# A spherical convolution block in float32: the forward transform with a scaled DFT table held stationary, waves turned by DMA, and four weight slots in the mixing

## The diff under test

The order of the operands in the forward DFT is turned round. ScalarE copies the transposed latitudes to SBUF unscaled, half a batch at a time. GpSimd makes, for each batch, eight copies of the DFT table scaled by the rows' 1/std (`scaled_table`), and these are the stationary operand (64 columns each): one matmul per latitude, alternating between the two column halves of the array. The waves come out with components and half-batches on the partitions; they are parked in DRAM and read back turned (latitudes on the partitions) by DMA. The Legendre sums then run as 64-row matmuls, alternating between real and imaginary row halves, 64 per sample. The spectra of all eight samples stay in SBUF (`x_spec`), so the mixing loads none. The passes of a sample are pipelined over batches: transposes of batch n, DFT of batch n - 3, and Legendre sums of an earlier sample in one round; row variances and scales are taken for two batches at once. The mixing has four weight slots, loads whole chunks four ahead, and the loads of the first three chunks are spread over samples 1 and 7. The reload of the first sample's x is issued when the fourth-last chunk has been multiplied, the last chunk is loaded whole, and the inverse Legendre table is loaded near the end of the mixing.

```diff
@@ -19,16 +19,15 @@
 CHUNKS = MODES // 2
 WEIGHTS = (MODES + 1) * 2 * C
 TERMS = MODES + 1
-LEG_WIDTH = (MODES - 1) * 2 * TERMS + 128
-ROWS = 2 * TERMS
 PAIRS = B // 2
 BATCH = 8
+HALF = BATCH // 2
 BATCHES = LAT // BATCH
-REGIONS = 3
-WAVES = C // 8
-POLES = CHUNKS // 2
-GROUPS = WAVES + POLES
-STATS = (3, 3, 3, 3, 4)
+TOTAL = B * BATCHES
+LAG = 3
+STATS = (2, 3, 3, 2, 3, 3)
+SLOTS = 4
+PIECES = ((0, 8), (8, 16), (16, 24), (24, TERMS))
 STEP = 1024
 STEPS = PIX // STEP
 TILES = STEP // 128
...
+        wt = [arena[:, s * WEIGHTS:(s + 1) * WEIGHTS].rearrange("p (t r o) -> p t r o", t=TERMS, r=2)
+              for s in range(SLOTS)]
+
+
+        xa = [arena[:, (1 + h) * WEIGHTS:(1 + h) * WEIGHTS + PIX] for h in range(2)]
+        at = 3 * WEIGHTS
+        zh = [arena[:, at:at + COMP * C // 2].rearrange("p (k c) -> p k c", c=C),
+              extra[:, COMP * C // 2:COMP * C].rearrange("p (k c) -> p k c", c=C)]
+        at += COMP * C // 2
+        dft_s = [arena[:, at + s * BATCH * COMP:at + (s + 1) * BATCH * COMP].rearrange("p (l k) -> p l k", k=COMP)
+                 for s in range(2)]
+        at += 2 * BATCH * COMP
+        zf = [arena[:, at + s * HALF * C:at + (s + 1) * HALF * C] for s in range(2)]
+        assert at + 2 * HALF * C <= SLOTS * WEIGHTS
+        u = [extra[:, s * BATCH * C:(s + 1) * BATCH * C].rearrange("p (l c) -> p l c", c=C) for s in range(4)]
+        c_leg = extra[:, COMP * C:COMP * C + CHUNKS * TERMS].rearrange("p (j t) -> p j t", t=TERMS)
+
+
...
+            def load_quarter(s, h, k):
+                sp.dma_start(xa[h][:, k * LOAD:(k + 1) * LOAD],
+                             xv[s, :, k * LOAD:(k + 1) * LOAD]).then_inc(s_xl[h][k], 16)
+
+            def load_piece(j, s, k):
+                t0, t1 = PIECES[k]
+                sp.dma_start(wt[s][:, t0:t1, :, :], w_spec[j, :, t0:t1, :, :]).then_inc(s_wl[s], 16)
+
+            def load_weights(j, s):
+                sp.dma_start(wt[s], w_spec[j, :, :, :, :]).then_inc(s_wl[s], 64)
+
+            def park_waves(p, h, r):
+
+                m = (2 * p + h) * BATCHES + r - LAG
+                k = (r - LAG) % BATCHES
+                sp.wait_ge(s_de, m + 1)
+                sp.dma_start(scratch[h if r >= LAG else 1 - h].rearrange("(p k q) -> p k q", k=BATCHES, q=HALF * C)
+                             [:, k, :], zf[(r - LAG) % 2]).then_inc(s_fo[(r - LAG) % 2], 16)
+
+            def turn_waves(p, h):
+
+                for e in range(2):
+                    sp.wait_ge(s_fo[e], 64 * (2 * p + h))
+                src = scratch[1 - h].rearrange("(p l c) -> p l c", p=128, c=C)
+                for half in range(2):
+                    for r in range(2):
+                        for e in range(2):
+                            k = 64 * e + 32 * r + 16 * half
+                            to = 64 * r + 32 * e
+                            sp.dma_start(zh[1 - h][to:to + 32, 16 * half:16 * half + 16, :],
+                                         src[k:k + 16, :, :].rearrange("k l c -> l k c")).then_inc(s_zh[half], 16)
 
             for tile, src in first_loads:
                 sp.dma_start(tile[:, :], src).then_inc(s_first, 16)
-            for h in range(2):
-                load_sample(h, h, True)
+            for k in range(LOADS):
+                load_quarter(0, 0, k)
             for tile, src in const_loads:
                 sp.dma_start(tile[:, :], src).then_inc(s_const, 16)
-            for h in range(2):
...
+            def forward(p, h, on):
+                s = 2 * p + h
+                for r in range(BATCHES):
+                    if r == LAG and on(-1, True):
+                        turn_waves(p, h)
+                    if on(r - LAG):
+                        park_waves(p, h, r)
+                    if r % 2 == 0 and on(r - 1):
+                        if r and on(2, True):
+                            sp.wait_ge(s_tb, s * BATCHES + r)
+                            load_quarter(s + 2, h, r // 2 - 1)
+                        elif r == 0 and on(1, True):
+                            sp.wait_ge(s_tb, s * BATCHES)
+                            load_quarter(s + 1, 1 - h, LOADS - 1)
+                    if isinstance(s, int):
+                        if s == 1 and r % 2:
+                            load_piece(0, 0, r // 2)
+                        if s == B - 1 and 1 <= r <= 4:
+                            if r == 1:
+                                sp.wait_ge(s_tb, (B - 1) * BATCHES)
+                            load_piece(1, 1, r - 1)
+                        if s == B - 1 and r >= 5:
+                            sp.wait_ge(s_tb, (B - 1) * BATCHES + 2 * (r - 5) + 2)
+                            load_piece(2, 2, r - 5)
+                        if s == B and r == 0:
+                            sp.wait_ge(s_tb, TOTAL)
+                            load_piece(2, 2, 3)
+
+            over_samples(sp, forward)
 
...
                                  spec_y[b + B * r, j0:j1, :, :].rearrange("j t o -> t j o")).then_inc(done, 16)
 
+            sp.wait_ge(s_dft, TOTAL)
+            sp.wait_ge(s_xe, 2 * B - 2)
+            load_weights(3, 3)
+            sp.wait_ge(s_xe, 2 * B)
+            for j in range(SLOTS):
+                sp.wait_ge(s_mix, j + 1)
+                load_weights(j + SLOTS, j)
+                store_chunk(j, j % 2)
+            with sp.Fori(1, CHUNKS // SLOTS - 1) as jj:
+                for e in range(SLOTS):
+                    j = SLOTS * jj + e
+                    sp.wait_ge(s_mix, j + 1)
+                    load_weights(j + SLOTS, e)
+                    store_chunk(j, e % 2)
+            j = CHUNKS - SLOTS
             sp.dma_start(inv_p, inv_legendre).then_inc(s_ip, 16)
...
+            sp.wait_ge(s_mix, j + 1)
             for k in range(LOADS):
                 sp.dma_start(xb[:, k * LOAD:(k + 1) * LOAD], xv[0, :, k * LOAD:(k + 1) * LOAD]).then_inc(s_xb[k], 16)
...
+            def scaled_table(m, a, r):
+
+                e, pair = r % 2, (r // 2 - 1) % 2
+                if e == 0:
+                    pool.wait_ge(s_lr, a + 1)
+                if not (isinstance(m, int) and m < 2):
+                    pool.wait_ge(s_dft, m - 1)
+                scale = ln_r[pair][:, BATCH * e:BATCH * e + BATCH]
+                nc.gpsimd.tensor_tensor(dft_s[e], c_dft[:, :].unsqueeze(1).broadcast_to([128, BATCH, COMP]),
+                                        scale.unsqueeze(2).broadcast_to([128, BATCH, COMP]), ALU.mult)\
+                    .then_inc(s_tab, 1)
+
+            def forward(p, h, on):
                 s = 2 * p + h
                 for r in range(BATCHES):
+                    a = s * (BATCHES // 2) + r // 2 - 1
+                    if r % 2 == 0 and on(r - 2):
+                        row_variance(a, (r // 2 - 1) % 2)
+                    if on(r + 1):
+                        if r < BATCHES - 1:
+                            group_norm(h, r + 1)
+                        else:
+                            pool.wait_ge(s_gab, s + 2)
+                            pool.sem_inc(s_turn_p, 1)
+                            group_norm(1 - h, 0)
+                    if on(r - 2):
+                        scaled_table(s * BATCHES + r - 2, a, r)
+
+            pool.wait_ge(s_gab, 1)
+            group_norm(0, 0)
+            pool.wait_ge(s_const, CONST)
             over_samples(pool, forward)
...
+            def longitudes(m, k):
+
+                pe.wait_ge(s_tab, m + 1)
+                pe.wait_ge(s_ua, m + 1)
+                if not (isinstance(m, int) and m < 2):
+                    pe.wait_ge(s_de, m - 1)
+                for q in range(HALF):
+                    for e in range(2):
+                        lat = HALF * e + q
+                        ins = nc.tensor.matmul(banks(4 + k % 2, 1)[COMP * e:COMP * e + COMP, q * C:(q + 1) * C],
+                                               dft_s[k % 2][:, lat, :], u[k % 4][:, lat, :], start=True, stop=True)
                 ins.then_inc(s_dft, 1)
 
...
+            def latitudes(y, h, i):
+
+                half = i // 4
+                if i % 4 == 0:
+                    if half or not (isinstance(y, int) and y == 0):
+                        pe.wait_ge(s_xe, 2 * y + half)
+                    pe.wait_ge(s_zh[half], 64 * y + 64)
+                for j in (2 * i, 2 * i + 1):
+                    for sel, (_, t0, terms) in enumerate(chunk_orders(j)):
+                        for r in range(2):
+                            rows = slice(64 * r, 64 * r + 64)
+                            at = (j % 8) * TERMS + t0
+                            ins = nc.tensor.matmul(banks(6 + r, 1)[:, at:at + terms], zh[h][rows, 2 * j + sel, :],
+                                                   c_leg[rows, j, t0:t0 + terms], start=True, stop=True)
+                if i % 4 == 3:
+                    ins.then_inc(s_leg, 1)
+
+            def forward(p, h, on):
                 s = 2 * p + h
                 for r in range(BATCHES):
...
             def product(j, e, slot, loaded, first, real=0):
 
```

(102 more changed lines are left out.)

368 lines of the change are left out of this document (116 added, 252 removed).

## The computation

```python
import jax, jax.numpy as jnp
# B=8, C=WIDTH=128, NLAT=64, NLON=128, HIDDEN=64, MH=MW=32, float32
def _sht(x):
    xf = jnp.fft.rfft(x, axis=-1) * jnp.asarray(2.0 * np.pi / NLON, x.dtype)
    return jnp.einsum('bckm,mlk->bclm', xf, jnp.asarray(_PCT_FWD))
def _isht(f):
    xk = jnp.einsum('bclm,mlk->bckm', f, jnp.asarray(_PCT))
    return jnp.fft.irfft(xk, n=NLON, axis=-1, norm='forward')
def _L0_conv_ref(x, ...):
    y = _ln_ch(x, ln1_g, ln1_b)                  # layer norm over the 128 channels
    xf = _sht(y)
    w = w_spec_r + 1j * w_spec_i                 # 128 x 128 x 32 x 32
    yf = jnp.einsum('bihw,oihw->bohw', xf[:, :, :MH, :MW], w)
    yf = jnp.pad(yf, ((0, 0), (0, 0), (0, LMAX - MH), (0, MMAX - MW)))
    y = _isht(yf)
    y = y + _conv1x1(x, skip_w, skip_b)
    y = _gelu(y)
    z = _ln_ch(y, ln2_g, ln2_b)
    z = _conv1x1(_gelu(_conv1x1(z, fc1_w, fc1_b)), fc2_w, fc2_b)
    return _gelu(y + z)
x = x + _L0_conv_ref(_gn(x), ...)                # _gn: group norm, 32 groups of 4 channels
```

## The kernel as it stood

| | before |
|---|---|
| median time of 3 runs | 974.62 us (974.15 to 975.3) |
| profiled execution: its time | 974.18 us |
| profiled execution: span of the core | 972.4 us |
| busy share of the span: TensorE, weight load, VectorE, ScalarE, GpSimd | 82%, 59%, 61%, 53%, 41% |
| the core's mean granted TensorE clock | 0.915 |
| last Legendre product of the forward stage ends | 298 us |
| first load of spectra in the mixing has landed | 309 us |
| last product of the mixing ends | 488 us |
| HBM read and written | 162.38 MB and 58.98 MB |

### Profiler output for the unedited kernel

The page is one execution under the profiler, slowest core; times in us unless marked ns, Lnnn a source line. Parts: engine busy times, 40 slices in busy tenths (PEclk is TensorE's granted clock), DMA queues, the critical chain, the costliest instruction groups (busy, mean ns, idle before and its releaser), DMA issues.

```text
span 972.4 us, 20697 instructions
## 1 busy us (share of the span) xinstructions
PE 799.3 (82%) x7254; PEld 577.4 (59%) x7254; DVE 589.9 (61%) x1829; ACT 513.1 (53%) x1098; POOL 393.9 (41%) x519
## 2 busy tenths in 40 slices
PE   1589999999995565555547999999999999999994
PEld 1388899989994454444434555555656555555541
DVE  5987798778511342333342677777767676777664
ACT  0688898889860120111121565555565555565662
POOL 1565555555500000000000455555655556565665
PEclk9589999999996786777777999999999999999996
DMA  9543553941976969999964358666676758665532
GB/s 367 182 145 126 163 165 135 107 196 17 233 331 187 393 232 417 400 400 400 349 175 114 125 210 286 230 242 221 244 260 236 246 210 276 237 240 201 187 135 105
DMA packets 106431, 221.92 MB, mean 228 GB/s; under 512 B 22806, under 2 KB 77590, under 8 KB 96022
## 3 DMA queue, kind: packets, MB, share of 16 engines
q1 hardware_dynamic: 106390, 221.39, 67.3%
HBM read 162.38 MB, written 58.98 MB: 228 GB/s over the span
## 4 chain that ended last, share of the span: by engine, by line
issue 31%; POOL 18%; PE 15%; ACT 13%; DMA 12%; DVE 8%; SPq 3%; POOLq 1%; ACTq 0%; DVEq 0%
POOL region_x L465 15%; DMA region_s<-spec_x 9%; ACT region_u L748 6%; ACT region_d L756 6%; PE ps L592 4%; PE ps L536 4%; DVE ln_st L935 3%; DVE gn_st L886 2%; POOL l_r L457 2%; PE ps L498 2%; PE ps L604 2%; PE ps L519 2%; SPq L302 2%; DVE region_l L1016 1%; DMA region_d<-spec_y 1%
## 5 line engine op out<-in xcount | busy, mean ns | idle before, releaser
L457 POOL TENSOR_TENSOR l_r<-l_w,minus_half 128x8 f32<-128x8 f32 x64 | 105.4, 1646 | 436.0 <-DVE l_w L927 436.0
L748 ACT ACTIVATE region_u<-ps,ln_r 128x128 f32<-128x128 f32 x512 | 166.9, 484 | 11.3 <-DVE ln_r L942 11.3
L816 ACT ACTIVATE region_x<-ps,gn_cur 128x1024 f32<-128x1024 f32 x64 | 71.2, 1113 | 165.2 <-PE ps L660 165.2
L465 POOL TENSOR_TENSOR region_x<-region_x,region_u 128x1024 f32<-128x1024 f32 x64 | 151.7, 2371 | 6.6 <-ACT region_x L838 6.6
L655 PE MATMUL ps<-region_u,skip_s 128*128 128x512 f32 x256 | 124.7, 610 | 12.3 <-DMA region_u<-spec_x 8.1
L519 PE MATMUL ps<-c_dft,region_u 128*128 128x128 f32 x1024 | 126.9, 279 | 7.5 <-ACT region_d L756 6.2
L1043 DVE TENSOR_TENSOR region_x<-ps,region_x 128x1024 f32<-128x1024 f32 x64 | 78.4, 1225 | 85.6 <-PE ps L701 85.6
L519 PEld LDWEIGHTS ps<-c_dft,region_u 128*128 128x128 f32 x1024 | 121.2, 192 | 10.4 <-ACT region_d L756 9.3
L935 DVE BATCH_NORM_STATS2 ln_st<-ps 128x6 f32<-128x128 f32 x512 | 109.7, 280 | 23.0 <-PE ps L498 20.7
L800 ACT ACTIVATE region_l<-ps 16x1152 f32<-16x1152 f32 (+1 forms) x32 | 34.1, 1067 | 160.5 <-PE ps L592 160.3
L1055 DVE BATCH_NORM_STATS2 l_st<-ps 128x6 f32<-128x128 f32 x512 | 107.6, 284 | 7.1 <-PE ps L673 5.8
(11 more groups left out here) (70 smaller groups left out, 1124.9 us busy)
## 6 DMA issues: line engine op xcount, KB each, us to landing
region_x<-in_w_spec SPq DMA_DIRECT2D x14, 4224.0 KB, 15.7
region_x<-in_x SPq DMA_DIRECT2D x32, 1024.0 KB, 4.8
region_u<-in_x SPq DMA_DIRECT2D x32, 1024.0 KB, 5.8
out_dram<-region_x SPq DMA_DIRECT2D x64, 512.0 KB, 3.2
spec_x<-region_u SPq DMA_DIRECT2D x64, 256.0 KB, 2.3
region_u<-spec_x SPq DMA_DIRECT2D x32, 512.0 KB, 7.0
spec_x<-region_s SPq DMA_DIRECT2D x32, 132.0 KB
region_u<-in_w_spec SPq DMA_DIRECT2D x1, 4224.0 KB, 14.0
```

Source lines behind the costliest of these rows:

```text
L457: nc.gpsimd.tensor_tensor(l2_r[i % 2][:, :], l2_w[i % 2][:, 3, :], minus_half[:, :], ALU.pow)\
L465: nc.gpsimd.tensor_tensor(ob[i % 2], r2[i % 2], xb[:, k * STEP:(k + 1) * STEP], ALU.add)\
L748: ins = nc.scalar.activation(u[h][:, :, k * BATCH + t], banks(2 * (k % REGIONS), 2)[:, t * 128:(t + 1) * 128], ACT.Copy, scale=ln_r[k % RE ...
```

## Expected

GpSimd was to bound the forward stage at 28.5 us a sample, transfers the mixing at 11.5 us a chunk. From 974.6 us, minus 55 for the earlier last product, plus 5 for the reload: 924, stated as 923 us, range 902 to 948.

## Measured

The edit cost 1.8% of the run time.

The changed kernel takes 992.2 us (median of 4, 988.4 to 995.0) against 974.9 us: ratio 1.0176, 95% interval 1.0141 to 1.0211. Forecast were 923 us. Times are medians and ratios compare means, over executions in the faster of two states in which the chip runs a kernel; one of the seven executions of the turn_spread experiment fell in the slower one, and its median alone includes it. The profiled execution has a span of 986.6 us (before 972.4), with a mean granted clock of 0.881 (before 0.915).

The account below looks back on a forecast made before the run.

Parts of the forecast that it names:

- Work of TensorE after the change: Forward stage: transposes 8.4, DFT 8.3 and Legendre sums 8.3 us make 25 us a sample, at 0.065 us per half-array instruction.
- The strongest case for a slower kernel: Forward stage: halves don't overlap, 320 instructions of 0.124 us cost 40 us a sample, kernel about 1,015 us; slower 0.06.
- The limit passes to GpSimd at 28.5 us a sample: Forward stage: GpSimd's norms, tables and variances take 25 us a sample, 28.5 with its waits for VectorE's scale.
- DMA, forecast at 25 us a sample: Forward stage: transfers of 8.4 MB a sample, estimated at 25 us, close behind GpSimd's limit.
- Start and tail: Forward stage: first transposes at 22 us; 30 us of lag, last turn and last Legendre rounds after eight samples.
- Mixing: Mixing stage: without spectra loads a chunk takes 11.5 us at 400 GB/s; last product at 433 us, against 488.
- Between mixing and inverse stage: End of mixing: the reload of x queues ahead of the last products' stores, 5 us lost.
- the inverse stage stays: Inverse stage: its 452 us are unchanged.
- The forecast's 280 us for the start of the mixing: End of forward stage: 22 us, plus 8 x 28.5, plus 30 us; mixing starts at 280 us, against 306 before.

Follow-up runs that it names:

- turn_spread: The changed kernel with the turning transfers spread over four rounds, two a round, each pair behind its round's park; two park buffers as before: 974.0 us.

## Looking back

### Why the prediction was wrong

**Outcome and main cause.** The kernel became 1.8% slower (992.2 against 974.9 us) because a sample of the forward stage takes 37.2 us instead of 31.7. Two causes make it so, one feeding the other. ScalarE waits about 8 us in each sample for one of only two park buffers (from which the waves are stored to DRAM), because the first store of a sample, its first park, is issued behind the eight transfers that read the last sample's waves back turned (7.5 us of issue) in the one queue. And TensorE, whose work (24.3 us at full clock) no longer fills a sample, stands idle at the turnover of each sample, loses its granted clock (1.00 to 0.50), and then works without a gap at half clock for 7 to 13 us (6 to 17 us once the first wait is gone). With four park buffers the kernel took 961.8 us; with eight idle-filling matmuls a sample besides it took 935.4 us, and the time of a sample fell from 37.2 over 32.4 to 27.3 us. The two together take off 57 us; the forecast missed by 69.

**Work of TensorE after the change: right.** Forecast were 0.065 us for an instruction of the DFT, which alternates column halves, and of the Legendre sums, which alternate row halves, and 25 us a sample in all. At full clock the trace has sixteen of either in 1.02 and 1.00 us (0.064 and 0.063 us each) and eight transposes in 1.02 us: 24.3 us over eight rounds. The strongest case for a slower kernel, that the halves don't overlap, did not come; the kernel is slower for another reason.

**The limit passes to GpSimd at 28.5 us a sample: the step that failed.** The sum of busy times was near: with four park buffers and the filled hole a sample takes 27.3 us, in which VectorE is busy 25.0 us (forecast 25) and GpSimd 21.9 us (forecast 25; both estimated from their busy time between 150 and 200 us). So even then it is VectorE and the DMA engines that are close to full, not GpSimd, and no row stood behind the 3.5 us of waiting that made 25 into 28.5. The step failed in what it took for granted. First, it counted transfers by bytes (25 us a sample) and not by order. It never asked what stands ahead of a park in a queue that is issued in program order, with only two buffers to bridge it. With fifteen sixteenths of the turn's bytes left out the kernel took 943.9 us (one execution); with the turn spread over four rounds, behind the parks, 974.0 us, with every byte in place. Second, it took the durations of TensorE at the full clock which the kernel before has throughout this stage (1.00 in every window from 60 to 300 us), and then freed TensorE from a fifth of its work. The engine that was busy 47 of 50 us kept its clock; the one that waits for others lost it in each sample. With four park buffers a wait of 1.8 us for VectorE, on top of smaller gaps, was followed by 17 us at 0.50. Only moving that wait changed nothing (959.3 against 961.8 us), since the idle time came back in other places; filling it brought 26 us.

**The clock and the queue.** The clock fell once in each sample, to 0.50 (1.2 GHz), after each turnover, and a park issued right behind the turn released its buffer after 7.3 us, while the median park of this stage lands 3.8 us after its issue. The Trainium skill, "TensorE: Matmul & The Clock Gate", section "HAM oscillation — how this bites in real kernels", describes a kernel in which a wait in every tile brings the slow clock back, so that each tile starts cold. The trace agrees in kind, with idle stretches of 1.7 to 9.8 us ahead of the group average. On the queue, the Trainium skill, "DMA: Bandwidth & Descriptors", section "Queues, rings and completion order", says that an engine consumes the descriptors of a ring in order. The trace is in line with it: 7.3 against 3.8 us.

**DMA, forecast at 25 us a sample: too small, but not the cause.** A share of 0.76 to 0.78 (from 150 us on) over 37 us is 28 to 29 us of engine time. The likely error is in the turn: where its runs of 512 bytes make up much of the traffic the engines read as full at 210 to 220 GB/s, against 423 GB/s for weights. It becomes a limit beside VectorE only when the rest is mended (share 1.08 at 27.3 us).

**Start and tail: 22 us right, 30 us too small.** Transposes begin at 22.7 us, forecast 22. From the last transpose (302.3 us) to the mixing it is 39 us, where 30 us were forecast behind the last sample: two parks of 5.8 us each, one after the other, the turn, and the last 128 Legendre instructions at half clock in two blocks of 7.0 us. In three of the runs that shortened the samples this stretch grew to 47 or 48 us (four park buffers, the same with the average moved, the turn spread), which ate part of what they gained.

**Mixing: right.** Four slots and no loads of spectra: forecast were 153 us from first centring to last product, measured 152.4, against 181.2 before. These 28.8 us are the change's only gain. The stage holds its length with the mends of the forward stage (153.6 us with four park buffers, 154.8 us with the filled hole besides).

**Between mixing and inverse stage: right in sign, too small.** 5 us were forecast for the reload of x ahead of the last stores; the stretch from last product to first sum grew by 10.2 us. The reload is what did it: VectorE stood 12.6 us for a store of products issued behind it. With three quarters of the reload issued later this stretch fell to 20.3 us (19.8 before the change), but the next one, from the first sum to the second, grew from 10.9 to 18.3 us, because the next sample's products then queued behind x, and the kernel took 992.0 us. So the reload costs its time at either of these two places in the queue; a third was not tried. That the inverse stage stays was right: 462.5 against 462.6 us.

**What stays open.** The forecast's 280 us for the start of the mixing was not reached even by the best variant (289.3 us, with four park buffers and the filled hole). There the stretch from the last transpose to the mixing is 48 us, with parks that land only 12.5 and 9.5 us after issue while pieces of the weights load, and the clock is at 0.50 from 246 to 296 us. No run moved the weight pieces. What size of hole, after what work, costs the clock is open too: with four park buffers a hole of 2.7 us at 44 us cost nothing. The filler was not tried on the changed kernel with its two park buffers, so what the clock alone costs there was not measured.

### What to carry to other kernels

Where a pipeline goes through a round trip to DRAM, count buffers in flight against what stands ahead of them in the same queue, not against the median landing time: here two buffers and eight transfers ahead of them cost a wait of 8 us a sample. When a change takes work off a fully busy TensorE, recompute its share at half clock as well, and look for one idle stretch per iteration: if TensorE is close to co-critical, the saved work can come back as slow clock. A handful of spare matmuls in the hole is a cheap test of that, and here a cheap cure.

### What the runs showed of the hardware that was not expected

- Adding 16 float32 matmul instructions (2.05 us) a sample made the kernel 26 us faster, through the granted clock: 1.00 instead of 0.83 from 150 to 200 us.
- With four park buffers, holes of 1.7 to 1.8 us, after 14 us or more in which TensorE was nearly always busy, were each followed by a fall to 0.50 that lasted 6 to 17 us of fully busy work. In the same run a hole of 2.66 us at 44 us was followed by none before 70 us, and in the kernel before, with 3.05 of 4 us busy from 88 to 92 us, the clock stayed at 1.00.
- Windows in which reads in runs of 512 bytes make up much of the traffic show a DMA share of 1.2 at 210 to 220 GB/s; weights in long runs 1.01 at 423 GB/s.
- The four quarters of the reload of x, ahead of the last stores of products in the queue, made such a store land 18.5 us after its issue; with three of the four moved behind, one landed after 10.5 us.
- 64-column and 64-row float32 matmuls that alternate between the halves cost 0.064 us each, against 0.124 us for full ones. At half clock they cost 0.12 us.
